# Heads of q and k in four row groups of nine float32 rows, in place of stacked bfloat16 parts that pass through DRAM

### Which function is being tuned?

```
qh = (layernorm(x) @ W_q.T).reshape(b, s, 16, 8)    # keys and values from ctx
scores = einsum(qh, kh), above the diagonal -inf
attn = softmax(scores / sqrt(8));  x += tanh(g[0]) * (attn @ vh) @ W_o.T + ...
x += tanh(g_ffn[0]) * ffn(layernorm(x));  x += tanh(g[1]) * attention(layernorm(x))
x += tanh(g_ffn[1]) * moe(layernorm(x))
```

### Which lines change?

The weights of q and k are laid out with zeros so that a projection puts head j of unit u on partitions 32u+1 to 32u+8 of the j-th 128 columns. Four float32 matmuls a block and side (L930 for k, L947 for q in the changed source) fill one bank, and one ScalarE copy a block and side brings it to SBUF (`copy_k` with a bias that puts ones into row 32u, `copy_q`). There are no parts, no DRAM buffers and no stacks. All projections go block by block.

A score matmul is float32 over nine rows, 32u to 32u+8. `scores:b` is one step for the whole block: it takes four banks, lays the mask into each, and then issues head 0 of units 0, 1, 2, 3, head 1 of units 0, 1, 2, 3, and so on. `scores_t:b` takes four banks in the same way. The maxima stay float32 (no `max_h`, `max_m`); one DMA a block puts them into rows 0, 32, 64 and 96 of q4. pr has eight buffers instead of four. In the feed-forward layer `norm_f` and `shift_f` are gone: VectorE subtracts the mean (`center_f`), and `step_f` multiplies by the reciprocal deviation. The `busy` steps are gone. All five orders are new.

```diff
-ROWS = 6 * DK
-MROW = 2
+ROWG = 32
+ROWS = 1 + DK
+NPR = 8
...
-            sp.dma_start(w_att[:, 0:2, :], a["w_att"][:, 0:2, :]).then_inc(s["watt_in"], 16)
+            sp.dma_start(wq[:, :, :], a["wq"]).then_inc(s["wq_in"], 16)
...
             def put_m(b):
                 sp.wait_ge(s["nm_copied"], b + 1)
-                sp.wait_ge(s[f"qk_in{CHUNK_OF[b]}"], 64)
-                half, tok = at(b)
-                for side in range(2):
-                    sp.dma_start(q_st[64 * side + ROWS:64 * side + ROWS + MROW, half, :, tok],
-                                 nm_t[side * MROW * NB:(side + 1) * MROW * NB, b % 2, :]
-                                 ).then_inc(s[f"m_in{b % 2}"], 16)
+                sp.dma_start(q4[0:P:ROWG, :, tokens(b)],
+                             nm_t[:, b % 2, :]).then_inc(s[f"m_in{b % 2}"], 16)
...
             act.dma_start(ctx_t[:, 0:P], a["ctx_t"][:, 0:P]).then_inc(s["ctx_in0"], 16)
+            act.dma_start(wk[:, :, :], a["wk"]).then_inc(s["wk_in"], 16)
...
+            def copy_k(b):
+                if b == 0:
+                    act.wait_ge(s["kone_made"], HU)
+                act.wait_ge(s["projk_ready"], b + 1)
+                act.activation(k4[:, :, tokens(b)], bank[BANK["proj_k", b]][:, :].rearrange(
+                    "p (j t) -> p j t", j=HU), ACT.Identity, bias=k_one[:, :]).then_inc(
+                        s["k_copied"], 1)
...
+            def center_f(b):
+                v.wait_ge(s["f_var"], b + 1)
+                if b >= 2:
+                    v.wait_ge(s["round_ready"], b - 1)
+                mark(("center_f", b), v.tensor_scalar(fx[:, b % 2, :], x[:, b, :], mv[:, 0, b, 0:1],
+                                                      None, ALU.subtract))
...
             def step_f(b):
                 needs(("amax_f", b))
-                then(v.tensor_scalar(fa[:, b, 1:2], fa[:, b, 0:1], EPS, 1.0 / QMAX, ALU.max,
-                                     ALU.mult))
-                v.reciprocal(fa[:, b, 2:3], fa[:, b, 1:2]).then_inc(s["f_inv"], 1)
+                v.wait_ge(s["f_rstd"], b + 1)
+                then(v.tensor_scalar(fa[:, b, 1:2], fa[:, b, 0:1], rs[:, 0, b, 0:1], EPS, ALU.mult,
+                                     ALU.max))
+                then(v.reciprocal(fa[:, b, 2:3], fa[:, b, 1:2]))
+                v.tensor_scalar(fa[:, b, 2:3], fa[:, b, 2:3], rs[:, 0, b, 0:1], QMAX, ALU.mult,
+                                ALU.mult).then_inc(s["f_inv"], 1)
...
+            def proj_k(b):
+                if b == 0:
+                    pe.wait_ge(s["wk_in"], 16)
+                pe.wait_ge(s[f"ctx_in{LOAD_OF[b]}"], 16)
+                o = take(BANK["proj_k", b], "k_copied", b + 1)
+                for j in range(HU):
+                    last = pe.matmul(o[:, P * j:P * j + P], wk[:, j, :], ctx_t[:, tokens(b)],
+                                     start=True, stop=True)
+                last.then_inc(s["projk_ready"], 1)
...
+            def scores(b):
...
+                for u in range(NU):
+                    o = take(BANK["scores", b][u], "max_done", NU * b + u + 1)
                     pe.matmul(o[:, :], ident_b[:, :], mask_b[:, :, :].rearrange("p j k -> p (j k)"),
                               start=True, stop=False)
-                    for j in range(HU):
-                        last = pe.matmul(o[:, P * j:P * j + P], q_st[rows_, half, hp + j, tok],
-                                         k_st[rows_, half, hp + j, tok], start=False,
+                for j in range(HU):
+                    for u in range(NU):
+                        last = pe.matmul(unit_bank("scores", u, b)[:, P * j:P * j + P],
+                                         q4[group_rows(u), j, tokens(b)],
+                                         k4[group_rows(u), j, tokens(b)], start=False,
                                          stop=(j == HU - 1))
-                    last.then_inc(s["s_ready"], 1)
-                return step
+                        if j == HU - 1:
+                            last.then_inc(s["s_ready"], 1)
...
-    wr_k:0 rd_k:0 wr_q:0 wr_k:1 load_ffn:0 wr_q:1 rd_q:0 rd_k:1 wr_k:2 rd_q:1 wr_q:2 wr_k:3
+    load_vo:0 load_ffn:0 put_m:0 load_ctx:0 put_m:1 put_m:2 load_cols:0 put_m:3 load_res:0
...
```

More of the change, by code:

```diff
@@ L1054, in scores_t @@
[L1054 to L1067 removed]
+                pe.transpose(o[0:H, 0:P], nmax[:, b % 2, :], ident[:, :]).then_inc(
+                    s["nmt_ready"], 1)
@@ L1324 @@
-    turn_z:6@5 logits:6@1 turn_z:7@0 places:6@2 logits:7@3 hres:0@4 hres:1@7 hres:2@6 hres:3@5
-    places:7@1 hres:4@0 hres:5@3 hres:6@2 hres:7@1"""
+    proj_k:0@0 proj_k:1@1 turn_x:0@2 turn_x:1@3 proj_k:2@4 proj_q:0@5 proj_q:1@6
+    scores:0@7+0+1+2 scores:1@3+4+5+6 v_proj:0@7 turn_x:2@0 turn_max:0@1 proj_k:3@2 proj_q:2@7
+    turn_x:3@0 v_proj:1@3 turn_max:1@1 scores:2@4+2+5+6 scores_t:0@7+0+3+1 proj_q:3@4 proj_k:4@2
+    values0:0@7 scores_t:1@5+0+3+6 values1:0 turn_max:2@4 values2:0 turn_x:4@2 sum_w:0@1
@@ new lines @@
+    proj_k:5@5 v_proj:2@0 values3:0 values0:1@3 scores:3@2+1+4+6 values1:1 proj_q:4@0 turn_o:0@7
+    values2:1 scores_t:2@5+2+1+0 values3:1 turn_c:0@4 turn_max:3@7 turn_x:5@6 proj_k:6@5
+    out_proj:0@3 values0:2@4 turn_o:1@2 values1:2 scores:4@1+3+6+7 proj_q:5@0 values2:2
+    values3:2 scores_t:3@2+5+1+3 turn_c:1@0 turn_max:4@6 turn_fq:0@4 turn_o:2@7 out_proj:1@2
+    values0:3@0 turn_x:6@5 turn_c:2@7 values1:3 gate:0@1 scores:5@2+4+5+7 up:0@6 out_proj:2@3
+    values2:3 values3:3 proj_q:6@1 scores_t:4@2+4+0+6 turn_fq:1@1 v_proj:3@3 turn_o:3@2
@@ new lines @@
+    proj_k:7@5 turn_max:5@7 gate:1@1 values0:4@3 up:1@2 turn_c:3@4 turn_x:7@0 out_proj:3@1
+    values1:4 values2:4 scores:6@4+5+0+2 values3:4 proj_q:7@7 scores_t:5@6+1+4+3 turn_ft:0@5
+    turn_fq:2@7 turn_o:4@0 turn_ft:1@6 down:0@5 gate:2@2 turn_max:6@7 values0:5@0 up:2@1
+    values1:5 turn_c:4@5 down:1@4 out_proj:4@2 values2:5 scores:7@6+5+1+7 values3:5 turn_fq:3@4
+    turn_ax:0@3 turn_ft:2@2 turn_o:5@6 scores_t:6@0+4+5+3 down:2@2 turn_c:5@6 gate:3@1 up:3@0
+    out_proj:5@6 turn_max:7@7 values0:6@2 turn_fq:4@4 att_scores:0@1 values1:6 gate:4@5
@@ new lines @@
+    values2:6 up:4@7 values3:6 turn_p:0@0 scores_t:7@4+3+6+1 turn_o:6@5 att_values:0@7
+    turn_ft:3@2 values0:7@0 values1:7 down:3@4 values2:7 turn_c:6@3 turn_fq:5@6 turn_ft:4@5
+    out_proj:6@2 gate:5@4 up:5@7 values3:7 down:4@1 turn_o:7@3 turn_ax:1@6 turn_ax:2@2
+    att_scores:1@5 turn_ax:3@0 turn_c:7@4 att_scores:2@6 out_proj:7@7 turn_z:0@3 turn_p:1@2
+    att_scores:3@4 turn_p:2@5 att_values:1@0 turn_ft:5@7 turn_p:3@6 logits:0@2 down:5@1
+    turn_fq:6@0 att_values:2@4 turn_fq:7@3 gate:6@7 up:6@2 att_values:3@5 gate:7@1 up:7@0
```

464 lines of the change are left out of this document (167 added, 297 removed).

### Where does the old version spend its time?

The page is one execution under the profiler, slowest core; times in us unless marked ns, Lnnn a source line. Parts: engine busy times, 40 slices in busy tenths (PEclk is TensorE's granted clock), DMA queues, the critical chain, the costliest instruction groups (busy, mean ns, idle before and its releaser), DMA issues.

```text
span 178.0 us, 3632 instructions
## 1 busy us (share of the span) xinstructions
PE 144.1 (81%) x1122; PEld 93.4 (52%) x1122; DVE 108.2 (61%) x355; ACT 93.3 (52%) x238; POOL 94.9 (53%) x225
## 2 busy tenths in 40 slices
PE   0899797299999989999866985799639946999990
PEld 0484343044545545555543853577425415999890
DVE  5577394077817867979986876848424265232444
ACT  2164032014742576789986886887435582666100
POOL 2599828006551575687689658464766320065500
PEclk9999999755699999999999697555555898799999
DMA  5647999991398000000099400000001012001043
GB/s 153 201 108 212 243 309 237 188 274 65 76 180 284 5 1 7 0 2 4 1 337 423 190 2 0 4 0 2 17 15 41 16 39 83 0 21 42 14 129 118
DMA packets 19026, 18.00 MB, mean 101 GB/s; under 512 B 7900, under 2 KB 17528, under 8 KB 18752
## 3 DMA queue, kind: packets, MB, share of 16 engines
q1 hardware_dynamic: 17920, 16.36, 32.9%
q0 software_dynamic: 512, 0.76, 1.4%
q10 hardware_dynamic: 576, 0.66, 1.0%
HBM read 12.22 MB, written 5.78 MB: 101 GB/s over the span
## 4 chain that ended last, share of the span: by engine, by line
PE 38%; DMA 16%; POOL 14%; DVE 11%; SPq 8%; issue 8%; ACT 3%; DVEq 0%; POOLq 0%; ACTq 0%
DMA q_st<-q_dram 8%; POOL rs L419 5%; PE bank L1254 5%; PE bank L1041 5%; PE bank L1038 5%; PE bank L1265 4%; SPq L246 4%; PE bank L1202 3%; SPq L234 3%; PE bank L1078 3%; DMA x<-x_in 2%; POOL ve L415 2%; PE bank L1134 2%; DMA moe<-moe_dram 2%; POOL nmr L427 2%
## 5 line engine op out<-in xcount | busy, mean ns | idle before, releaser
L753 DVE TENSOR_REDUCE nmax<-bank 128x4 f32<-128x512 f32 x32 | 21.5, 686 | 20.4 <-PE bank L1041 20.3
L404 POOL TENSOR_SCALAR_AFFINE_SELECT pr<-pr 128x512 f32<-128x512 f32 x32 | 20.5, 657 | 20.9 <-ACT pr L525 20.8
L525 ACT ACTIVATE pr<-bank 128x512 f32<-128x512 f32 x32 | 18.0, 594 | 3.9 <-PE bank L1078 2.1
L1038 PE MATMUL bank<-mask_b,ident_b 128*128 128x512 bf16 x32 | 14.1, 442 | 5.9 <-DMA q_st<-q_dram 5.8
L471 POOL DMA_INDIRECT moe_dram<-zeros,tok_i x8 | 7.8, 970 | 17.0 <-DVE zeros L950 15.8
L419 POOL TENSOR_TENSOR rs<-ve,half_neg 128x1 f32<-128x1 f32 (+1 forms) x24 | 15.0, 626 | 2.0
L1078 PE MATMUL bank<-pr,v_st 128*32 128x128 f32 x256 | 13.4, 300 | 2.7 <-POOL pr L404 2.7
L1041 PE MATMUL bank<-k_st,q_st 48*128 48x128 bf16 x128 | 14.2, 239 | 0.0
L658 ACT ACTIVATE h_t<-bank,cols 128x128 f32<-128x128 f32 x32 | 9.1, 368 | 8.0 <-PE bank L1254 8.0
L1041 PEld LDWEIGHTS bank<-k_st,q_st 48*128 48x128 bf16 x128 | 8.1, 102 | 9.9 <-issue 9.9
L1213 PE MATMUL bank<-ones_b 128*128 128x512 bf16 x52 | 11.7, 379 | 0.0
(11 more groups left out here) (179 smaller groups left out, 369.3 us busy)
## 6 DMA issues: line engine op xcount, KB each, us to landing
iw<-iw_in SPq DMA_DIRECT2D x1, 2048.0 KB, 8.7
ow<-ow_in SPq DMA_DIRECT2D x1, 2048.0 KB, 13.1
w_raw<-w_ffn_in SPq DMA_DIRECT2D x1, 768.0 KB, 5.4
k_st<-k_dram SPq DMA_DIRECT2D x2, 384.0 KB, 9.0
q_st<-q_dram SPq DMA_DIRECT2D x2, 384.0 KB, 5.8
rows<-rows_in SPq DMA_DIRECT2D x1, 576.0 KB, 8.8
disp_dram<-zeros SPq DMA_DIRECT2D x1, 516.0 KB, 3.1
part<-disp_dram SPq DMA_DIRECT2D x2, 258.0 KB, 3.0
```

The source lines that it names most:

```text
L404: g.affine_select(out=pr[:, n % 4, :, :], in_=pr[:, n % 4, :, :], compare_op=ALU.is_ge, fill=0.0, base=0, pattern=[[0, HU], [1, P]], chann ...
L525: act.activation(pr[:, n % 4, :, :], bank[BANK[f"scores_t{u}", b]][:, :].rearrange("p (j q) -> p j q", j=HU), ACT.Exp, scale=float(DK) ** ...
L753: v.tensor_reduce(nmax[:, b % 2, side, hp:hp + HU], bank[BANK[f"scores{u}", b]][:, :].rearrange("p (j k) -> p j k", j=HU), AX.X, ALU.max, ...
L1038: pe.matmul(o[:, :], ident_b[:, :], mask_b[:, :, :].rearrange("p j k -> p (j k)"), start=True, stop=False)
```

### How long did it take before?

| | |
|---|---|
| median of 3 runs | 183.21 us |
| the profiled execution | 179.88 us |
| its span, first to last instruction | 178.0 us |
| mean granted clock of TensorE | 0.854 of 2.4 GHz |
| TensorE busy (matmul) | 144.1 us, 81% |
| VectorE busy | 108.2 us, 61% |
| ScalarE busy | 93.3 us, 52% |
| POOL busy | 94.9 us, 53% |

### Faster or slower?

Change in run time: -9.2%.

The changed kernel takes **164.34 us**, the median of 4 runs (164.2 to 164.5); the kernel before takes 182.47 beside it (180.39 to 183.84). The ratio is 0.908, 95% interval 0.902 to 0.914. The forecast was 171, in a range of 161 to 183. The profiled execution took 164.30 us, its span is 162.6, and TensorE's mean granted clock is 0.923, up from 0.854. Executions of one kernel can differ by some per cent, the longer ones at a lower granted clock, so where a profiled execution lies off its median its time stands beside the reading.

What follows compares the result with a forecast made beforehand. Bound: q and k's trip through DRAM to 53.5 us, then mostly TensorE. Block 2's gate matmul at 66.8 + 97.9 after it + 2.7 owed - 1.5 shorter chain = 165.9 span; + 1.9 + 3.3 = 171 us, range 161 to 183.

Steps and rivals of the forecast that it cites:

- The bound: Up to 53.5 us, q and k's way through DRAM holds the kernel: q_st waits of 7.37 and 6.66 us, then clock 0.50.
- TensorE's work: Matmuls and transposes up to block 2's gate matmul: 52.8 us at full clock, 46.0 left after block 0's scores.
- TensorE's share: TensorE busy 88% (82 to 94) from block 0's scores to block 2's gate matmul, the landmark, putting that at 66.8 us.
- the rival of the banks: scores and scores_t take four of eight banks at once, so late readers stop TensorE; slower than before, chance 0.10.
- The start: x's second load lands at 7.7 us behind wider weights; first mask at 12 to 14, block 0's scores done about 14.5.
- After the landmark: From block 2's gate matmul to the end: 97.9 us as before, plus 2.7 owed, minus 1.5 for the feed-forward chain.
- the shorter chain: Feed-forward without shift_f and norm_f: 0.6 us a block, on the path in two or three of the last six blocks: -1.5.
- One sign: After the first scores, no wait of TensorE on a DMA should be over 2 us.
- From span to median: Added to the 165.9 us span: 1.9 for execution over span and 3.3 for median over profiled execution, giving 171.
- In turn: Rival: a block's sixteen score matmuls (a phase) run one after another, 40 us more, 211 us; chance 0.04.
- two wide: Rival: only two row groups run side by side, sixteen score matmuls take 1.8 us, not 0.9; 184 us, chance 0.07.
- The rival of the clock: TensorE stays at its lower level up to the first scores_t, so 8.4 us take as much again: 179 us, chance 0.09.

Runs made afterwards that it cites:

- no_transfers: The kernel before, without the DRAM writes of q's and k's parts and the reads of the stacks, which hold a constant: 171.35 us, ratio 0.948.
- start_all: The changed kernel with 8 filling matmuls before the first projection, a small activation at ScalarE's start, and wq's load behind x's second: 163.38 us, ratio 0.900.
- one_row_group: The changed kernel with all four units' score matmuls on the first row group (rows 0 to 8): 245.7 us, ratio 1.347.

### Why was the prediction right, and where it was off?

*The bound.* Right: the waits on q_st's reads and the low clock behind them. no_transfers shows 8.0 us at the third gate for what followed the first scores; the rest of the 16.1 us is argued.

*TensorE's work.* I had 46.0 us left after block 0's scores. From 14.96 to 63.99 us TensorE was busy 97.7% (the row 11.2 to 64.0), so some 47.9. The phase is 0.89 to 1.10 us, as predicted (0.9, and 0.1 for a change of shape), four wide: 3.76 in turn is 3.4 to 4.2 times as long. By the Trainium skill's 3.07, measured with 32 rows and 512 columns (TensorE: Matmul & The Clock Gate, section on packing small matmuls), it would have been an estimated 1.17 (3.6 / 3.07; the prediction has 1.16); here the four tiles gave more. The weight loads of the four groups did not go in turn either; the thirty-two of a phase lie within 0.98 us (13.79 to 14.77).

*TensorE's share.* This step failed, to the good side: 88% (82 to 94) was forecast, 97.7% measured. I had taken the share from two stages of the old order (in the second, TensorE waited 2.7 us for `pr` alone); from the first scores to the third gate the new order has 1.2 us of waits in all. With 46.0 us of work the landmark would have come at 61.6; with the 47.9 it came at 63.99 in place of 66.8. What forbids the rival of the banks is the view of waits from 13.8 to 64 us, with 0.4 us for the maxima:

```profile
PE bank L939 <- ACT pr L464: 0.6, 1, 0.6
PE bank L993 <- DVE nmax L679: 0.4, 1, 0.4
PE bank L1008 <- POOL pr L340: 0.2, 1, 0.2
```

*The start.* The first mask at 12.83 us and block 0's scores done at 14.96 were as forecast, by two errors that cancel. x's second load landed at 5.92, not at 7.7: the wider weights did not hold it up. But the first projections ran at half the rate (sixteen records in 3.79 us, I had counted 1.8), and ScalarE's table load, 1.28 us, which before had run in idle time, now stood behind the wait for the first projection. start_all took the second out and most of the first (2.27 us).

*After the landmark.* 99.1 forecast, 98.6 measured. But of the two terms in it the 1.5 us of the shorter chain could not be shown; the sum is right, its parts are not proven. One sign did not hold to the letter: TensorE waits 3.5 us for a DMA ahead of the experts, as it did before (3.3).

*From span to median.* I added 3.3 us because the profiled execution of before lay that far under its median. That was wrong, and the number fell into its range with this error in it: before's runs lie between 180.39 and 183.84, those of the changed kernel between 164.2 and 164.5, and its profiled execution (164.30) is at its median. Of the 6.7 us by which 171 is too high, 3.3 are this and 3.3 are the span (165.9 against 162.6).

*The rivals.* In turn (211 forecast, 245.7 measured as one_row_group) and two wide (184 forecast, 180.4 measured) have the right size for the phase. What I left out of them is the clock: for one_row_group it costs more than the phases themselves. The rival of the clock I had tied to idle time alone. The range held all the same, since with four row groups alternating the clock did not fall ahead of 100 us.

### What carries over to other kernels?

Price a stage of TensorE by its time at full clock and then ask what keeps the clock there: in these runs a wait, and also a stretch of matmuls with one or two row groups at work, was paid a second time in the clock behind it. Where small matmuls can stand on different row groups, issue them alternating; the same sixteen in another order of loops took 2.5 times as long. A step's share taken from old stages is not a property of the work but of the order, and so is the worth of a chain: the short one brought nothing in the old order, and the new order lost 10.9 us without it.

### What did the runs show of the hardware that was not expected?

- The granted clock fell to the lower level with TensorE busy 98 to 99% of the time: 0.88 with two row groups (in an execution 4.7 us over the median), 0.81 with the units in turn, 0.67 with one row group, 1.00 with four.
- Exchanging two loops, with the same matmuls in the same banks, took a phase from 1.10 to 2.75 us. With units of four float32 matmuls on one row group each, only a part of what four groups can do side by side was found (2.75 against 3.76 us in turn). The kernel before found more: there four bfloat16 matmuls on one half of the rows and four on the other, one behind the other in the program, start in pairs.
- A table load of ScalarE (1.28 us) stood at 7.32 us in the changed kernel, whose first ScalarE step has two waits, one of them an instruction of its own ahead of the load. With a small activation ahead, which has one wait, it stood at 2.67; and in the kernel before, whose first step has one wait, it ran ahead of that wait:

```profile
2.66 1.28 ACT L487 ACT_TABLE_LOAD   x1 [2.66 <-issue]
5.05 0.27 ACT L487 CAST part<-bank 128x128 bf16<-128x128 f32 x1 [1.10 <-PE bank L995]
```
